# Dense products of a transformer block in fp32 instead of split fp16, norms scaled by a diagonal, and an order of finer steps

**Profile.** One profiled execution on the slowest core, in us unless ns is written; L12 is line 12 of the kernel. 1 busy time (PEld: TensorE's weight loads), 2 busy tenths in 40 slices (PEclk: granted clock), 3 DMA queues, 4 the chain that ended last, 5 costly groups with the idle time before them and its releaser, 6 DMA issues. The chain is left out here.

```text
span 410.5 us, 7669 instructions; the slowest of 8 cores (400.5 to 410.5 us)
## 1 busy us (share of the span) xinstructions
PE 249.9 (61%) x3052; PEld 189.7 (46%) x3052; DVE 227.3 (55%) x510; ACT 146.7 (36%) x276; POOL 162.8 (40%) x185
## 2 busy tenths in 40 slices
PE   0030595987865977776585599620405988877660
PEld 0020443545744746654353356520305888877550
DVE  2548469237126252543938676567656966786520
ACT  1032153253421401240240547621333756655430
POOL 6610052462308020320403535345153566676533
PEclk9999996799786556655855559955555999999995
DMA  8798012005102200220022132340351233322311
GB/s 180 140 217 179 2 42 56 2 3 147 50 2 63 74 0 4 78 60 0 13 66 57 41 95 71 75 128 0 94 156 39 51 48 55 55 41 37 53 20 19
DMA packets 21603, 25.79 MB, mean 63 GB/s; under 512 B 4268, under 2 KB 16816, under 8 KB 21568
## 3 DMA queue, kind: packets, MB, share of 16 engines
q1 hardware_dynamic: 18112, 21.18, 20.8%
q0 software_dynamic: 3456, 4.13, 6.9%
HBM read 22.37 MB, written 2.93 MB: 62 GB/s over the span
## 5 line engine op out<-in xcount | busy, mean ns | idle before, releaser
L548 POOL TENSOR_TENSOR wexps<-stage,wexps 128x576 f16<-128x576 f32 (+2 forms) x32 | 47.1, 1490 | 51.8 <-ACT wexps L1236 51.8
L844 POOL DMA_INDIRECT out_dram<-yg,row_out x18 | 34.2, 1898 | 29.5 <-DMA out_dram<-yg,row_out 14.0
L869 PE MATMUL banks<-ident,z 108*128 108x108 f16 x108 | 11.3, 287 | 54.5 <-DVE z L1411 54.5
L869 PEld LDWEIGHTS banks<-ident,z 108*128 108x128 f16 x108 | 9.0, 139 | 56.7 <-DVE z L1411 37.5
L1703 DVE TENSOR_TENSOR he<-he,he 128x384 f16<-128x384 f32 x36 | 19.8, 559 | 18.9 <-ACT he L1341 18.8
L835 POOL DMA_INDIRECT xg<-z_rows,row_in x18 | 22.5, 1252 | 16.9 <-DVE row_in L1647 5.5
L1241 ACT ACTIVATE xT<-banks 128x972 f16<-128x972 f16 x10 | 9.8, 980 | 46.3 <-PE banks L869 46.3
L781 POOL TENSOR_SCALAR rstd<-mv 108x3 f32<-108x3 f32 x10 | 2.8, 280 | 58.3 <-DVE mv L1384 58.3
L1288 ACT ACTIVATE prob<-banks 108x1800 f32<-108x1800 f32 x6 | 10.0, 1672 | 41.0 <-PE banks L992 41.0
L1236 ACT ACTIVATE wexps<-stage 128x768 f16<-128x768 f32 (+1 forms) x32 | 23.2, 756 | 2.4 <-DMA stage<-in_L_ffn_W_dram 2.3
L904 PE MATMUL banks<-cwrep,prob 112*108 112x192 f32 (+1 forms) x24 | 8.2, 531 | 23.1 <-DVE prob L1433 23.1
(11 more groups left out here) (243 smaller groups left out, 700.7 us busy)
## 6 DMA issues: line engine op xcount, KB each, us to landing
xin<-in_x_dram SPq DMA_DIRECT2D x12, 392.0 KB, 6.9
stage<-in_L_ffn_W_dram SPq DMA_DIRECT2D x16, 288.0 KB, 3.3
stage<-in_L_ffn_W_dram SPq DMA_DIRECT2D x8, 384.0 KB, 3.5
stage<-in_L_ffn_W_dram SPq DMA_DIRECT2D x16, 192.0 KB, 3.5
z_rows<-z SPq DMA_DIRECT2D x2, 324.0 KB
stage<-in_L_attn_mlp_w_dram SPq DMA_DIRECT2D x2, 288.0 KB, 3.4
out_dram<-hx SPq DMA_DIRECT2D x2, 243.0 KB
stage<-in_L_attn_mlp_w_dram SPq DMA_DIRECT2D x1, 384.0 KB, 4.0
```

What stands on the lines that cost most here:

```text
L548: engine.tensor_tensor(dst[1], stage[slot_of[k]][r, 0:n], dst[0][r], ALU.subtract).then_inc(done, 1)
L844: pool.indirect_dma_start(out=out, out_offset=rows_of(row_out, i), in_=yg[i % NYG][:, :], in_offset=None, compute_op=ALU.add).then_inc(add ...
L869: ins = nc.tensor.transpose(o[:, part * L + t * P:part * L + (t + 1) * P], s.x16[:, t, part * DA:(part + 1) * DA], ident16[0:P, 0:P])
```

**Old kernel.**

| what | before |
|---|---|
| time, median of 3 runs | 411.84 us (410.01 to 416.59) |
| span of the profiled execution, slowest core | 410.5 us |
| spans of the eight cores | 400.5 to 410.5 us |
| busy: TensorE, VectorE, ScalarE, GpSimd | 249.9, 227.3, 146.7, 162.8 us |
| TensorE busy, granted clock, 45 to 95 us | 40.7 of 50 us, 0.86 |
| the same, 95 to 145 us | 37.7 of 50 us, 0.70 |
| the same, 145 to 195 us | 36.1 of 50 us, 0.57 |
| the same, 195 to 245 us | 34.2 of 50 us, 0.57 |
| the same, 245 to 297 us | 26.1 of 52 us, 0.70 |
| the same, 309 to 405 us (experts) | 69.2 of 96 us, 0.93 |
| share of the scatter-adds in the chain that ended last | 11% of the span |

**Computes.**

```python
h = tok(x, channel_weights)             # sums of 16 x 16 pixels, 196 tokens of 192
h = concatenate([h, txt], axis=1)       # 324 tokens a sample
h = h + block(_layernorm(h))
h = h + ffn(_layernorm(h))

def block(x):
    xn = _ln(x, ln1_g, ln1_b)
    qkv = xn @ attn_qkv_w + attn_qkv_b              # 12 heads, causal window of 64, softmax
    ao = attention(qkv) @ attn_proj_w + attn_proj_b
    qkv2 = xn @ ssm_qkv_w + ssm_qkv_b               # q2, k2 = elu(.) + 1.0001, causal sums
    so = _ln(linear_attention(qkv2) @ ssm_out_w + ssm_out_b, ssm_ln_g, ssm_ln_b)
    x2 = x + (ao + so) @ out_w + out_b
    h = gelu(_ln(x2, lnm_g, lnm_b) @ mlp_w1 + mlp_b1)
    return x2 + (h @ mlp_w2 + mlp_b2)

def ffn(x):
    gate = x @ Wg + bg
    scores, idx = top_k(gate, 2)                    # of 8 experts
    y = gelu(x @ W1[e] + b1[e]) @ W2[e] + b2[e]     # summed with the scores of the two
```

**Change tried.**

- All weights of the block are loaded once in fp32, straight to where they are used; only the experts' weights are still split. The low parts of those are now all made on VectorE, none on GpSimd.
- Activations stay fp32: there is no split. A dense product is two fp32 matmuls (128 and 64 rows of the contraction) instead of five fp16 ones.
- A norm writes centred tokens times the gain; the reciprocal deviation goes into a diagonal matrix with which the turning product is made, and the shift is added when PSUM is read. The first two norms are one: both scales are computed from one set of moments.
- Residuals and biases are opened in PSUM by matmuls with the identity and with ones; the projection of the attention is accumulated into the same bank as the turned second branch.
- GELU is computed once per hidden tile instead of twice.
- The experts' biases are split once for all eight experts and go through a small DRAM tensor.
- A separate order of steps is written out for each engine, and a table of PSUM tiles.
- Of a spare tile of the experts only the first layer's weights are copied; the second layer's are read where they lie.

```diff
+        ORDERS = dict(
+            pe=(
+                "0.tok.0 0.tok.1 0.tok.2 0.T.0 0.qk.0 0.qk.1 1.tok.0 0.qk.2 0.qk.3 0.v.0 0.v.1 1.tok.1 0.v.2 1.tok.2 0.sc.0 0.pa.0 "
+                "1.T.0 0.pb.0 1.qk.0 1.qk.1 1.qk.2 1.qk.3 1.v.0 1.v.1 1.v.2 0.at.0 1.sc.0 0.qk.4 0.qk.5 1.pa.0 1.pb.0 0.sc.1 1.at.0 "
...
+        def run_steps(engine, stage, after=lambda n, name, k: None):
+            for step in ORDERS[engine].split():
+                n, name, k = step.split(".")
+                n, k = int(n), int(k)
+                stage[name](samples[n], k)
                 after(n, name, k)
 
 
...
-        def pieces():
-            def width(dst, src, n):
-                yield "wide", n, (dst[:, 0], dst[:, 1]), [(slice(0, 128), src[0:DA])]
-                yield "rest", n, (dst[:, 2], dst[0:DB, 3]), [(slice(0, DB), src[DA:D]), (slice(DB, 128), src[DA:D])]
-
-            yield from width(wqkv[:, :, 0], qkv_w, 3 * D)
-            yield from width(wqkv[:, :, 1], sqkv_w, 3 * D)
-            yield from width(wsout, sout_w, D)
-            yield from width(wproj, proj_w, D)
-            yield from width(wm1, mlp_w1, HID)
-            yield from width(wout, out_w, D)
-            yield from width(wg, Wg, NE)
-            yield from halves(wm2, mlp_w2)
-
...
-        def cut_low(engine, eng, k):
-
-            kind, n, dst, _ = all_pieces[k]
...
-                r = slice(0, DB) if kind == "rest" else slice(0, 128)
-                engine.tensor_tensor(dst[1], stage[slot_of[k]][r, 0:n], dst[0][r], ALU.subtract).then_inc(done, 1)
-
...
+            def load_weight(name, w, from_):
+                sp.dma_start(w[:, 0], from_[0:DA]).then_inc(weight_loaded[name], 16)
+                sp.dma_start(w[0:DB, 1], from_[DA:D]).then_inc(weight_loaded[name], 16)
+
             def store_rows(s):
 
+                rows = lambda b: b[s.n * L:(s.n + 1) * L, :].rearrange("(t p) d -> p t d", t=T)
+                sp.wait_ge(s.hx_saved, 4)
+                sp.dma_start(rows(out), s.hx[:, :, :]).then_inc(s.rows_stored, 16)
                 sp.wait_ge(s.z16_ready, 1)
-                rows = lambda b: b[s.n * L:(s.n + 1) * L, :].rearrange("(t p) d -> p t d", t=T)
                 sp.dma_start(rows(z_rows), s.z16[:, :, :]).then_inc(s.rows_stored, 16)
-                sp.dma_start(rows(out), s.hx[:, :, :]).then_inc(s.rows_stored, 16)
-
-            row = lambda b, r=1: b.rearrange("(o d) -> o d", o=1).to_broadcast((r, b.shape[0]))
...
-            for k in range(NPQ, len(all_pieces)):
-                load_piece(k)
...
+            load_weight("wsout", wsout, sout_w)
...
+            for m in range(NSLOT):
+                load_piece(m)
+            load_weight("wm1", wm1, mlp_w1)
+            sp.dma_start(wm2[:, :, :], mlp_w2.rearrange("(j p) d -> p j d", p=128)).then_inc(weight_loaded["wm2"], 16)
+            load_weight("wg", wg, Wg)
+            sp.wait_ge(bias_stored, 32)
...
-            def deviation(s, k):
-                pool.wait_ge(s.var_ready, k + 1)
+            def rs(s, k):
+                pool.wait_ge(s.var_ready, k - (k > 0) + 1)
                 hold(pool)
-                pool.tensor_scalar(s.rstd[:, :], s.mv[:, :, 1], EPS, None, ALU.add).then_inc(s.eps_added, 1)
-                pool.wait_ge(s.eps_added, k + 1)
-                pool.tensor_tensor(s.rstd[:, :], s.rstd[:, :], mhalf[:, :], ALU.pow).then_inc(s.rstd_ready, 1)
-
...
-            def transpose_split(s, k):
-                pe.wait_ge(s.x16_ready, k + 1)
-                o = open_tile(s, ("xT", k))[:, :].bitcast(fp16)
-                for t in range(T):
-                    for part in range(3):
-                        ins = nc.tensor.transpose(o[:, part * L + t * P:part * L + (t + 1) * P],
-                                                  s.x16[:, t, part * DA:(part + 1) * DA], ident16[0:P, 0:P])
-                ins.then_inc(s.fullsem(("xT", k)), 1)
-
-            def terms(a, b):
-
-                return ((a(0, 128, 0), b(0, 128, 0)), (a(0, 128, 1), b(0, 128, 0)), (a(0, 128, 0), b(0, 128, 1)),
-                        (a(0, 128, 2), b(0, 128, 2)), (a(0, DB, 2), b(0, DB, 3)))
-
-            def token_major(o, k_xT, t, w, c, bias, start=True):
-                parts = terms(lambda r0, r1, m: k_xT[r0:r1, m, t * P:(t + 1) * P], lambda r0, r1, m: w[r0:r1, m, c])
-                mm(o, ones[:, :], brow[:, bias:bias + c.stop - c.start], start=start, stop=False, skip_group_check=True)
-                for i, (a, b) in enumerate(parts):
-                    ins = mm(o, a, b, start=False, stop=(i == 4), skip_group_check=True)
-                return ins
-
-            def feature_major(o, k_xT, w, c):
-                parts = terms(lambda r0, r1, m: k_xT[r0:r1, m, :], lambda r0, r1, m: w[r0:r1, m, c])
-                for i, (a, b) in enumerate(parts):
-                    ins = mm(o, b, a, start=(i == 0), stop=(i == 4))
-                return ins
-
...
+                if k in (0, 3, 4):
+                    pe.wait_ge(s.diag_ready, {0: 1, 3: 2, 4: 3}[k])
+                if k in (0, 3, 4, 5):
+                    from_ = s.xn
+                else:
+                    for r in range(NR):
+                        wait_read(pe, s, (("o_T", "so_T")[k - 1], r))
+                    from_ = (s.ao, s.so)[k - 1].rearrange("p t h e -> p t (h e)")
+                if k == 3:
+                    a, b = s.at(("TA", k)), s.at(("TB", k))
+                else:
+                    a, b = open_tile(s, ("TA", k)), open_tile(s, ("TB", k))
+                for o, rows, c, name in ((a, 128, slice(0, DA), ("TA", k)), (b, DB, slice(DA, D), ("TB", k))):
+                    for t in range(T):
+                        cols_t = o[0:rows, t * P:(t + 1) * P]
+                        if k in (0, 3, 4):
+                            ins = mm(cols_t, from_[:, t, c], s.diag[:, t, :], start=(t == 0 and k != 3), stop=(t == T - 1), skip_group_check=True)
+                        else:
+                            ins = nc.tensor.transpose(cols_t, from_[:, t, c], ident[0:P, 0:P])
+                    ins.then_inc(s.fullsem(name), 1)
+
...
+            def qk(s, m):
+                half, of_half = m // 4, m % 4
+                a, b = wait_xT(s, 0)
+                pe.wait_ge(weight_loaded[f"wqkv{half}"], 32)
+                if m == 0:
+                    pe.wait_ge(cols_ready, 1)
+                o, first = open_tile(s, ("qk", m))[:, 0:L], of_half % 2 * D
+                for chunk, (k, x_T) in enumerate(((128, a), (DB, b))):
+                    w = wqkv[0:k, chunk, half, :]
+                    if of_half < 2:
+                        ins = mm(o, w[:, first:first + 128], x_T, start=(chunk == 0), stop=(chunk == 1))
+                    else:
+                        for j in range(HR):
+                            c = first + 128 + j // 2 * 32
+                            ins = mm(o[32 * j:32 * j + 32], w[:, c:c + 32], x_T, start=(chunk == 0), stop=(chunk == 1), skip_group_check=True)
+                ins.then_inc(s.fullsem(("qk", m)), 1)
+
...
+            def proj(s, _):
+                a, b = wait_xT(s, 1)
+                pe.wait_ge(weight_loaded["wproj"], 32)
+                for name, rows, c in ((("TA", 3), 128, slice(0, DA)), (("TB", 3), DB, slice(DA, D))):
+                    o = open_tile(s, name)[0:rows, 0:L]
+                    mm(o, wproj[:, 0, c], a, start=True, stop=False, skip_group_check=True)
+                    mm(o, wproj[0:DB, 1, c], b, start=False, stop=False, skip_group_check=True)
+
...
+            def hid(s, j):
+                a, b = wait_xT(s, 4)
+                if j == 0:
+                    pe.wait_ge(weight_loaded["wm1"], 32)
+                o = open_tile(s, ("hid", j))[:, 0:L]
+                mm(o, wm1[:, 0, j * 128:(j + 1) * 128], a, start=True, stop=False)
+                mm(o, wm1[0:DB, 1, j * 128:(j + 1) * 128], b, start=False, stop=True).then_inc(s.fullsem(("hid", j)), 1)
+
...
-                    o = open_tile(s, ("ye", pair)) if j == 0 else s.at(("ye", pair))
-                    for t in range(t0, t1):
-                        if j == 0:
-                            mm(o[0:P, (t - t0) * D:(t - t0 + 1) * D], ones[:, :], brow[:, bm2:bm2 + D], start=(t == t0), stop=False,
...
-                                     start=False, stop=(j == NJ - 1 and i == 2), skip_group_check=True)
-                    if j == NJ - 1:
-                        ins.then_inc(s.fullsem(("ye", pair)), 1)
...
+            def sec(s, j):
+                wait_read(pe, s, ("hid", j))
+                if j == 0:
+                    pe.wait_ge(weight_loaded["wm2"], 16)
+                for pair, (t0, t1) in enumerate(PAIRS):
+                    for t in range(t0, t1):
+                        ins = mm(s.at(("ye", pair))[0:P, (t - t0) * D:(t - t0 + 1) * D], s.bm[:, j % NM, t * P:(t + 1) * P], wm2[:, j, :],
+                                 start=False, stop=(j == NJ - 1), skip_group_check=True)
+                    if j == NJ - 1:
```

(145 more changed lines are left out.)

1120 lines of the change are left out of this document (449 added, 671 removed), and 29 rows, old and new, of tables (TILES, act, dve, pe).

**After the run.** Run time went down by 13.6%.

| what | before | after |
|---|---|---|
| time, median | 413.07 us (4 runs) | 353.23 us (4 runs, 350.35 to 369.07) |
| ratio to before, 95% interval | | 0.864 (0.852 to 0.875) |
| span of the profiled execution, slowest core | 410.5 us (core 5) | 348.4 us (core 3) |
| spans of the eight cores | 400.5 to 410.5 us | 338.3 to 348.4 us |
| mean granted clock by core | 0.739 to 0.792 | 0.857 to 0.893 |

A ratio leaves out executions over 1.5% above the fastest of their kernel or with one die behind the other, here that of 369.07 us, in which one core took 367.2 us and the next 352.9 us. The kernel is faster by 13.6%, far more than forecast, and TensorE is busy for 35 us longer in a shorter span.

The account below looks back on a forecast made before the run. It took mostly a chain of short steps between engines as the bound, TensorE second. 411.8 - 10 (start) + 9 (TensorE) - 13 (second half) - 9 (seam) = 388.8 us, with finer order 386 us; range 360 to 405 us.

Parts of the forecast that it names:

- the finer order should fill a few more gaps, so 386 us: Whole kernel: the new order of steps fills some further gaps, taking the summed 388.8 us to 386 us.
- The start: From the first sample's tokens to its first turning product, TensorE idle 24.4 to 42.6 us: shorter norm chain, 10 us off.
- TensorE's extra work: fp32 products instead of five fp16 ones, 28 hidden tiles, wider value tiles, second MLP layer: 9 us more on TensorE.
- The rival named in the forecast: fp32 at lowered clock bounds TensorE from 45 to 245 us, fixed order blocks engines: about 422 us; slower by over 2%: 0.08.
- The second half's shorter chains: Four norm stages: splits, affine steps and half of the GELUs leave the chains, scaling gets faster; 13 us off.
- The slow scaling: Norm stages: with GpSimd no longer splitting weights, a scaling of 1.59 us a piece comes nearer to 0.5 us.
- The seam: Between block and experts: row stores no longer wait behind the last weight loads and go out at once; 9 us off.
- The expert stage: Behind the block, about 309 to 405 us: follows its chain of scatter-adds, which the change leaves alone.

**Why the prediction was wrong.**

The direction was right and the size was not: 386 us forecast, range 360 to 405, measured 353.2.

**Main cause of the outcome.** The order written per engine keeps TensorE supplied, and with fewer gaps it is granted a higher clock. With one coarse order like the old one put back over all the new operations the kernel took about 401 us (0.979 of before), so the order is worth about 47 us. In the block TensorE's idle time fell from 78.7 to 17.4 us and its mean clock rose from 0.67 to 0.78 (the profile's view gives 0.68 and 0.88, but reads 1.00 in the first part, where TensorE ran at half speed until 68 us).

**The step that failed** is "the finer order should fill a few more gaps, so 386 us": 3 us for what is worth 47. The forecast summed durations at the clock that the old rows showed, and took the clock as given. Yet the rows had it: in the stretches from 95 us on, where TensorE was 50 to 75% busy, the clock was 0.57 to 0.70. Gaps cost twice, once as idle time and once through the clock behind them. Two runs show this by themselves: a gap of 1.6 us filled with useless products gave back 19 us (0.817 against 0.864 of before), and a made gap of 4.3 us cost 15 us.

The Trainium skill says on this, in "TensorE: Matmul & The Clock Gate", section "What's actually happening", that the default state is throttled and activity releases the throttle. The fall behind a gap agrees with it. The rise doesn't come as promptly here as one would read from it: TensorE was busy for 40.00 of 40 us between 160 and 200 us in every core, at a mean clock of 0.50 to 0.56; the measurement decides.

**The start**, put at 10 us less, gave 18.4. The shorter chain of norms took 12.4 us off (18.2 to 5.8), and the tokens were done 6.0 us earlier. That second part wasn't in the sum: the new order makes the patches of a sample group by group as the loads land, and not after all six. With the old order put back the tokens were done at 21.4 us and the first turning product came at 29.6 us, so some 5 of the 18.4 us are the order's.

**TensorE's extra work**, put at 9 us more, was far under-sized, and in its direction right: its work at full clock rose from 117 to 159 us in the block, by some 40 us. The forecast compared a hidden tile at 1.3 us with one of five fp16 products at 1.2 us, both means over stretches at mixed clocks. At full clock two tiles of that size, of queries and keys, took 2.80 us after and 1.85 us before, so a tile costs 0.47 us more and not 0.1; the hidden tiles, some of them at the low clock, took 1.8 us each. With the dense products made light (bf16, half of each operand left out) the kernel took 30 us less, 324.0 us. That the cost didn't show in the total is the doing of fewer gaps and a better clock. The rival named in the forecast, TensorE the bound and its clock low, is what the old order comes near to in the block, where it took 259.9 us against 253.4 before. Its time was given as 422 us, but its own terms (25 us instead of 9, and nothing back in the second half) add up to 418 us.

**The second half's shorter chains**, put at 13 us less over the norm stages, are of the right kind. With the old vector and scalar work put back ahead of five turning products and of the second MLP layer the kernel took 374.1 us, 20 us more, of which 7.4 us lie in the start and 15 us in the block. The slow scaling that was to come down from 1.59 us did, to 0.47 us, but GpSimd's absence is not the whole reason. Before, the pieces beside a GpSimd split took 1.3 to 3.3 us and the others 0.37 us; with the weights' low parts put back on GpSimd the scaling took 0.47 us beside it too, now that it reads PSUM and no longer SBUF. What GpSimd slows there is the diagonal, 1.05 us instead of 0.27 us. That kernel took 18 us more by its slowest core, whose TensorE ran at half speed for some 40 us longer than the others' for a reason that is open; the other cores took only 5 to 9 us more.

**The seam**, put at 9 us, gave 9.0 us: from the last choice of experts to the first gather 4.0 us instead of 13.0. That the number fits is partly luck, as its cause was named only in part. Before, the gather (309.0 us) did wait last for the row stores behind the weight loads, which landed at 308.1 us. But VectorE also had the splits of two experts' biases between the choice (296.0 us) and the places (304.9 us), and the gather's rows were ready only at 306.7 us. Stores that go out at once would by themselves have won 1 to 2 us (an estimate from these times); the rest needed the bias splits out of the way.

**The expert stage**, taken as untouched, gave 2.7 us of its 101.5 us. No run takes it apart.

What stays open is how long a low clock lasts once it has come. In the changed kernel it was 41 to 44 us behind the gap at 158 us, and 7 to 17 us behind gaps of 2.2 to 2.7 us near 50 to 58 us in four of the cores; behind the gap made at 80 us it was about 20 us. In the other four cores TensorE was still at half speed when the early gap came and stayed so until about 68 us, though in the slowest core it had been busy from 29 to 58 us without a break. A gap of 0.9 us near 124 us brought 3 us of low clock in one core and none in the others. How the order's 47 us divide between idle time and clock is seen only in the rows (25 us of idle and 17 us of busy time in one core), and the two depend on each other. The old operations in the new order weren't tried as a whole, and the coarse order that was put back is like the old one, but not that list itself.

**What to carry to other kernels.**

Where TensorE is half to three quarters busy with a mean clock of 0.57 to 0.70, as here, count a gap for more than its length: the work behind it can run at half speed for a while. Look in the windows for the place where the granted clock falls, find the gap ahead of it, and fill it with other work, or with useless products if nothing else is ready. Operations that make each step shorter paid here only once the order let TensorE use the time: they were worth 2.1% (1.4 to 2.8%) under the old order, and the part of them that was taken out under the new order was worth 20 us.

**What the runs showed of the hardware that I had not expected.**

- The clock can stay low for far longer than the gap that brought it on, also under full load: 40.00 of 40 us busy at a mean of 0.50 to 0.56 in all eight cores, behind a gap of 1.6 to 2.1 us.
- A granted clock of 1.00 is not to be trusted in the first part of a span. In the chain of the changed kernel the same groups of products take twice as long near 29 us as near 69 us, though the windows show 1.00 for both:

```profile
29.23 5.55 PE banks L783 x8
...
68.78 2.80 PE banks L783 x8
```

  So the block ran at half speed until about 68 us. TensorE was busy for some 40 us between 24.2 and 68 us in this core; at full clock it would have needed 20 (an estimate).
- How long that first slow part lasts differs between cores: with the weights' low parts put back on GpSimd it ended at about 107 us in the slowest core (372.5 us) and at about 68 us in core 5 (352.5 us).
- TensorE takes bf16 operands as every second 16-bit element of an fp32 tile: with the dense products so, the lower half of each operand left out, the kernel took 324.0 us.
